# Graph network kernel: marks made tile by tile, with tensor_scalar instead of scalar_tensor_tensor

### What does this kernel compute?

```python
# first layer, two steps
edge_feat = jnp.concatenate([h[src], h[dst]], axis=-1)
messages = _mlp2(edge_feat, msg_W1, msg_b1, msg_W2, msg_b2)
att = jax.nn.sigmoid(_mlp2(edge_feat, att_W1, att_b1, att_W2, att_b2))
weighted = messages * att
aggregated = jax.ops.segment_sum(weighted, dst, num_segments=num_nodes)
...
# last layer
xW = jnp.einsum('ni,rio->rno', x, W)
msg = xW[edge_type, src] * deg_inv[dst][:, None]
agg = jax.ops.segment_sum(msg, dst, num_segments=num_nodes)
return agg + x @ self_loop
```

### Which lines change?

In both passes the single scalar_tensor_tensor over 4 x 128 columns, whose two inputs are broadcast views, becomes four tensor_scalar instructions of 128 columns, which take the destination word as a per-partition scalar. The semaphore is raised once, by the fourth.

```diff
@@ last_pass, vector @@
                 eng.wait_ge(s_done, i * RING + q + 1)
-                eng.scalar_tensor_tensor(mark[:, q, :, :], k.tile_no[:, 0:P].unsqueeze(1).to_broadcast([P, QUAD, P]), 0.0,
-                                         words[:, bass.ds(at, QUAD), D_LOC].unsqueeze(2).to_broadcast([P, QUAD, P]),
-                                         ALU.add, ALU.is_equal).then_inc(s_mark, 1)
+                for j in range(QUAD):
+                    last = eng.tensor_scalar(mark[:, q, j, :], k.tile_no[:, 0:P], words[:, bass.ds(at + j, 1), D_LOC], None,
+                                             ALU.is_equal)
+                last.then_inc(s_mark, 1)
@@ attention_pass, vector @@
                     eng.wait_ge(s_done, g + 1)
-                    eng.scalar_tensor_tensor(mark[:, q, :, :], k.tile_no[:, 0:P].unsqueeze(1).to_broadcast([P, QUAD, P]), 0.0,
-                                             words[:, bass.ds(at, QUAD), D_LOC].unsqueeze(2).to_broadcast([P, QUAD, P]),
-                                             ALU.add, ALU.is_equal).then_inc(s_mark, 1)
+                    for j in range(QUAD):
+                        last_mark = eng.tensor_scalar(mark[:, q, j, :], k.tile_no[:, 0:P], words[:, bass.ds(at + j, 1), D_LOC], None,
+                                                      ALU.is_equal)
+                    last_mark.then_inc(s_mark, 1)
```

### What did one profiled run look like?

One profiled execution on the slowest core, in us unless ns is written; L12 is line 12 of the kernel. 1 busy time (PEld: TensorE's weight loads), 2 busy tenths in 40 slices (PEclk: granted clock), 3 DMA queues, 4 the chain that ended last, 5 costly groups with the idle time before them and its releaser, 6 DMA issues. The chain is left out here.

```text
span 7383.2 us, 95615 instructions
## 1 busy us (share of the span) xinstructions
PE 5241.3 (71%) x29088; PEld 3584.8 (49%) x29089; DVE 3086.9 (42%) x7292; ACT 1770.8 (24%) x4343; POOL 2387.4 (32%) x2473
## 2 busy tenths in 40 slices
PE   3557766666767676666679899999999986343333
PEld 2345546666666566666654444444444443233232
DVE  6889955555555455555566421212112123111011
ACT  2039953333333333333320100101001012000000
POOL 0000026666664566666610000000000002666665
PEclk6679988888888888888889999999999997555555
DMA  1039953333333333333338355454554523111111
GB/s 72 1 125 328 328 182 102 101 103 103 103 102 74 106 101 103 102 101 103 101 134 304 130 192 187 143 194 136 194 193 138 192 94 157 48 45 46 47 46 50
DMA packets 416540, 942.73 MB, mean 128 GB/s; under 512 B 61857, under 2 KB 272982, under 8 KB 406230
## 3 DMA queue, kind: packets, MB, share of 16 engines
q1 hardware_dynamic: 312150, 672.91, 26.9%
q0 software_dynamic: 104192, 267.02, 13.2%
HBM read 735.13 MB, written 204.56 MB: 127 GB/s over the span
## 5 line engine op out<-in xcount | busy, mean ns | idle before, releaser
L1799 POOL DMA_INDIRECT ring<-rows,stage x1632 | 1596.7, 978 | 1660.4 <-issue 1014.7
L1677 POOL DMA_INDIRECT ring<-rows,stage x808 | 780.5, 966 | 2842.6 <-ACT stage L1661 2467.5
L1871 PE MATMUL ps<-here,spread 128*128 x3264 | 1092.5, 465 | 821.3 <-DVE ring L1829 557.2
L1324 PE MATMUL ps<-strip,trans_part 128*128 128x512 f16 (+1 forms) x8232 | 1606.3, 356 | 23.2 <-DVE trans_part L1241 23.2
L1324 PEld LDWEIGHTS ps<-strip,trans_part 128*128 128x128 bf16 x8232 | 756.5, 98 | 928.0 <-issue 77.2
L1871 PEld LDWEIGHTS ps<-here,spread 128*128 128x128 f32 x3264 | 651.6, 222 | 947.9 <-issue 879.7
L1829 DVE TENSOR_TENSOR ring<-ring,ps 128x512 f32<-128x512 f32 x816 | 560.8, 687 | 1208.9 <-remote 574.5
L1728 PE MATMUL ps<-ring,mark 128*128 128x128 f32 x1616 | 420.7, 417 | 694.9 <-issue 423.4
L1889 PE MATMUL ps<-ring,mark 128*128 128x128 f32 x3264 | 766.7, 325 | 0.0
L1728 PEld LDWEIGHTS ps<-ring,mark 128*128 128x128 f32 x1616 | 345.4, 302 | 770.2 <-issue 769.2
L1889 PEld LDWEIGHTS ps<-ring,mark 128*128 128x128 f32 x3264 | 643.7, 219 | 64.5
(11 more groups left out here) (332 smaller groups left out, 5076.7 us busy)
## 6 DMA issues: line engine op xcount, KB each, us to landing
strip<-adj SPq DMA_DIRECT2D x392, 800.0 KB, 4.3
adj<-piece SPq DMA_DIRECT2D x120, 640.0 KB, 4.0
locs<-loc_rows SPq DMA_DIRECT2D x420, 128.0 KB
ahead<-ahead_piece SPq DMA_DIRECT2D x125, 320.0 KB, 4.1
back<-back_piece SPq DMA_DIRECT2D x125, 320.0 KB, 4.5
sheet<-ahead SPq DMA_DIRECT2D x25, 1600.0 KB, 7.7
sheet<-back SPq DMA_DIRECT2D x25, 1600.0 KB, 7.6
ring<-rows,stage POOLq DMA_INDIRECT x2440
```

The lines of the kernel that those rows point to most:

```text
L1324: last = eng.matmul(k.ps[:, b, 0:cols], part[:, (step * NW + w) % TABLES, m, t * D:(t + 1) * D], strip[:, at % RING, c0:c0 + cols], start= ...
L1677: eng.indirect_dma_start(ring[:, t, :], None, rows, bass.IndirectOffsetOnAxis(stage[:, t:t + 1], 0)).then_inc(s_full[q], 16)
L1799: eng.indirect_dma_start(ring[:, t, :], None, rows, bass.IndirectOffsetOnAxis(stage[:, t:t + 1], 0)).then_inc(s_full[q], 16)
L1871: last = eng.matmul(hid[:, j, :], spread[:, q, t * P:(t + 1) * P], here[:, bass.ds(cols[t] * 2, W2)], start=True, stop=True)
```

### What were the times without the change?

| what | value |
|---|---|
| median of 3 runs | 7392.21 us (7384.4 to 7398.77) |
| the profiled execution's own time | 7385.15 us |
| its span | 7383.2 us |
| VectorE (DVE) busy | 3086.9 us, 42% |
| GpSimd (POOL) busy | 2387.4 us, 32% |
| TensorE (PE) busy | 5241.3 us, 71% |
| first layer's marks | 1043.8 to 3751.7 us of the span |
| last layer's marks | 6256.3 to 7355.6 us of the span |

### What was expected?

Little VectorE work was taken to be on the path: TensorE's expansion bounds steady first-layer quads, GpSimd's gathers and landing rows the last pass. 7392 plus about 8 us gave 7400 us, range 7362 to 7435.

### Faster or slower?

The edit hardly moved the run time (+0.3%).

The changed kernel took 7420.35 us (median of 26 runs, 7396.48 to 7450.89); the kernel before, run beside it, 7396.23 us (27 runs, 7384.4 to 7409.63). The ratio is 1.003, with a 95% interval of 1.0021 to 1.0038: slower by 0.3%, 24 us. The profiled execution has a span of 7411.0 us.

The account below looks back on a forecast made before the run.

Parts of the forecast that it names:

- "no change": Whole kernel: a time within 0.2% of the kernel before, given a chance of 0.44.
- the last layer doesn't matter: Last layer's pass: VectorE idles 965 us before 202 marks, nearly 5 us each; GpSimd's gathers and landing rows set the pace.
- in a steady quad of the first layer the longer marks hide: First layer: VectorE idles 0.82 us between mark and add, waiting for TensorE's expansion; the longer marks fit in there.
- some 70 quads that can't hide them: First layer: one quad in six, about 70, pays 0.1 to 0.4 us more, 7 to 28 us in all.
- those quads catch up after late rows: First layer: only in quads catching up after late rows does the add follow directly, 0.60 us after the mark's start.
- a part is regained in later waits for rows: First layer: part of the 7 to 28 us of longer marks comes back in later waits for rows.
- the forecast's other side: Both layers: four short marks let GpSimd write descriptors in between; 0.07 us on 610 quads gives 7350 us; faster, chance 0.24.

### Why was the prediction right or wrong?

The forecast was 7400 us, within 7362 to 7435, with "no change" as the likeliest class. The measured 7420 us lies in the range, but the change was slower by 0.3%, which had a chance of 0.32, and the loss is 24 us where 8 us were forecast. The range was wide enough for either; that the number fell into it says little for the mechanism.

Right: that the last layer doesn't matter. VectorE was idle 965 us before its 202 marks there, and with the last layer's marks alone narrow the kernel took 7433.05 us against 7431.71 (ratio 1.0007, 0.9998 to 1.0016).

Right: that in a steady quad of the first layer the longer marks hide. After the mark VectorE adds TensorE's expansion of the destination's features to the gathered rows, two adds a quad. The first add waited for TensorE in 255 of 408 quads before and 252 after, and from mark to add it stayed 1.39 us.

Right in size, unproven as a cause: the estimate that narrow marks take 0.1 to 0.4 us a quad more, paid in some 70 quads that can't hide them. The add followed directly in 95 quads before and 110 after, 0.17 us later, which makes 16 to 19 us. The step that didn't hold up is the next one, that such a delay adds to the end. With the first layer's wide mark made twice, 0.6 us of VectorE more in every quad, the kernel took 7385.32 us against 7392.21 (ratio 0.9985, 0.9976 to 0.9994). The waits before the adds took up all of it: VectorE was busy 239 us longer and waited 237 us less, most of that before the first add of a quad and 75 us in the long waits (over 2.9 us, 568 us in all before). So VectorE's added time by itself doesn't explain the 24 us. It is not ruled out as a part: the doubled mark also lengthened GpSimd's issues, and the two may cancel.

Wrong: that those quads catch up after late rows, and that a part is regained in later waits for rows. In the first layer of the kernel before hardly an add waited for a gather. Its adds' idle time by what ended it (us, times; "remote" is an update whose sender the view can't name, "issue" no wait that it can see):

```profile
  remote: 574.5, 122
  PE ps L1871: 401.1, 434
  issue: 223.9, 163
  DMA ring<-rows,stage: 7.6, 2
```

By the trace's record of semaphore updates all 122 "remote" ones are late signals of TensorE too. Of the 117 waits over 2.9 us, 113 ended within 0.03 us after TensorE raised the semaphore of the expansion, 4.1 us (median) after the expansion's modelled end.

Right as an effect, wrong as a gain: the forecast's other side, that a wide mark holds back GpSimd's issuing and narrow ones let it in. Two rows of GpSimd's and VectorE's timeline in the last layer of the kernel before show the hold; an undisturbed issue takes 0.95 us:

```profile
6560.55 0.69 DVE L1688 SCALAR_TENSOR_TENSOR mark<-tile_no,by_dst 128x512 f32<-128x512 f32 x1 [3.60 <-remote]
6560.62 1.44 POOL L1677 DMA_INDIRECT ring<-rows,stage  x1 [0.30 <-issue]
```

The change shortened the issues by 35.5 us in the first layer (978 to 957 ns) and by 15 us in the last (780.5 to 765.7 us). 0.07 us on 610 quads had been set down for it, 43 us, and 50 us came. No gain shows at the end. GpSimd gets to its next wait sooner and stays there: of its 282 pauses over 0.45 us in the first layer's two passes before (605 us), 257 (561 us) ended with s_done, by which TensorE frees a slot of the ring, and 278 of 301 (629 of 668 us) after. The Trainium skill, "GPSIMD Engine Reference", section "Key points", says that GpSimd shares its SBUF interfaces with VectorE and contends with instructions of two SBUF inputs or in a two-port mode. The trace agrees for two inputs: the mean issue was 978 ns with one wide mark a quad and 1001 ns with two. For the two-port mode no run here shows which instructions were in it.

The main cause of the measured 24 us is the first layer's narrow marks. Its stretch grew by 27 us of the span's 28, and the last layer adds none: with the first layer's marks alone narrow the kernel lost as much as with the whole change (7415.02 and 7414.62 us beside 7396.12). In VectorE's rows the marks grew by 82 us and the idle time before the adds fell by only 54, which leaves 28 us. In GpSimd's rows issuing got 35.5 us shorter and the idle time between issues 56.1 us longer (1660.4 to 1716.5 us), which leaves 20.6 us. Both sums tell where the time is and not why the 82 us were not taken up, when 239 us of the wide mark made twice were. TensorE's clock is not the reason: when the change was run again on another chip the granted clock was 0.841 to 0.845, against 0.840 on average in the kernel before beside it, and one matmul of the expansion took 464 and 465 ns in the profiles.

One thing that goes with the losses is GpSimd's stalling. Its busy and idle time in the first layer, which added up are little but the length of that stretch, for the kernels on chips where the kernel before took 7392 to 7396 us (each from one profiled execution, while the ratio is over all; that of the mark made twice was the slowest of its 11):

| first layer's marks | GpSimd busy + idle, us | profiled execution, span us | ratio (interval) |
|---|---|---|---|
| wide, made twice | 1633.8 + 1622.6 = 3256.4 | 7389.1 | 0.9985 (0.9976 to 0.9994) |
| wide (before) | 1596.7 + 1660.4 = 3257.1 | 7383.2 | 1 |
| four scalar_tensor_tensor | 1566.8 + 1705.5 = 3272.3 | 7405.6 | 1.0014 (1.0006 to 1.0023) |
| four tensor_scalar, last layer wide | 1558.6 + 1722.6 = 3281.2 | 7411.4 | 1.0036 (1.0022 to 1.0049) |
| one tensor_scalar, three of four marks another tile's | 1574.6 + 1714.1 = 3288.7 | 7419.7 | 1.0045 (1.0033 to 1.0058) |
| four tensor_scalar (the change), run again | 1560.3 + 1730.7 = 3291.0 | 7419.2 | 1.0027 (1.0018 to 1.0036) |

Every narrow or shorter mark goes with less issuing, more idle time and a loss. Counted in GpSimd's timeline, pauses over 0.45 us in the two passes went from 282 (605 us) to 301 (668 us), and runs of eight issues without a pause from 117 to 97; with the mark made twice there were 282 pauses (570 us) and 115 such runs. A steady quad takes TensorE about 5 us and GpSimd four times 1.25, 5.0 us, so the two are nearly level. A possible reading is that GpSimd, no longer held back, finishes its four issues just before the next slot is free and has to stop, where before it went straight on. That reading is argued, not shown. It doesn't explain all: a scratch tensor_scalar beside the wide mark, which left GpSimd's issues as they were (980 ns), still cost 21 us (ratio 1.0026), while the scratch scalar_tensor_tensor of four times the columns cost nothing. The two ran on different chips, and on the first one narrow marks in the first layer alone cost 62 us (7493.79 us against 7431.71) where they cost 19 us on another, so their sizes can't be set side by side. Whether the operation counts for something, or VectorE's time costs and the holding back of GpSimd gives back, no run here parts: each edit but that scratch tensor_scalar changed both. Why TensorE's signals come so late stays open too.

### What carries over to other kernels?

Before a longer instruction on a busy engine is priced as a loss, ask what the engine waits for a few steps later: here the waits before the adds took up 237 of 239 us, and doubled marks cost nothing. Shorter work on an engine is no gain either where it waits for another engine's signal: GpSimd's saved 35.5 us returned as idle time. Busy and idle time of one engine added up give the length of the stretch; they find the place of a loss, not its cause. To test a reading, lengthen the suspect instruction by itself with the same operation, several times over: a single small dose of another operation had pointed the other way. And look at what else the edit changes, as GpSimd's issues here.

### What did the runs show that was not expected?

More work did not make the kernel slower: 239 us more of VectorE busy (3086.9 to 3325.6 us) went with a time 0.15% lower (ratio 0.9985, 0.9976 to 0.9994).

An add waits about 5 us every few quads, mostly the second of a quad, with TensorE and ScalarE standing still too. By the modelled ends of the matmuls TensorE's part was done long before, but the semaphore record of the kernel before shows that TensorE's signal came 4.1 us (median) after that end, and the add 0.02 us after the signal (113 of 117 waits). A modelled end of a matmul is thus no proof that its result was there. What held the signal back wasn't found. No packet of the instruction queues was seen in the second pass of the kernel before, from 2436 to 3760 us, so the fetching of code doesn't show as the reason. In 88 of the 117 the last update by a gather's landing lies within 0.2 us of the add's start, in 49 of 117 with the wide mark made twice; that is a coincidence in time, not a shown cause.

The same edit, the first layer's marks alone, cost 62 us on one chip (ratio 1.0081, 1.0065 to 1.0097) and 19 us on another (1.0036, 1.0022 to 1.0049), where the kernel before took 7431.71 and 7396.12 us. On the first the granted clock was 0.829 to 0.834 with the edit and 0.837 on average without, and one matmul of the expansion took 480 ns in the profile, 463 ns on the second.
